# Two PSUM evictions per token tile of a delta-rule attention move from VectorE to ScalarE

**Trace summary.** One profiled execution on the slowest core, in us unless ns is written; L12 is line 12 of the kernel. 1 busy time (PEld: TensorE's weight loads), 2 busy tenths in 40 slices (PEclk: granted clock), 3 DMA queues, 4 the chain that ended last, 5 costly groups with the idle time before them and its releaser, 6 DMA issues.

```text
span 6452.1 us, 47894 instructions; the slowest of 8 cores (6410.5 to 6452.1 us)
## 1 busy us (share of the span) xinstructions
PE 2737.7 (42%) x14150; PEld 1361.0 (21%) x14344; DVE 3978.4 (62%) x4257; ACT 1064.5 (16%) x1295; POOL 198.7 (3%) x296
## 2 busy tenths in 40 slices
PE   0133333333333143535352467756776424444443
PEld 0022222222222021212121222222222212112121
DVE  0477777777777548383838354536545485765745
ACT  0221111211112100000000126601663000000000
POOL 0001100101110000000000000000000000000000
PEclk9955556555565576777675789979898767766766
DMA  7011111111111112222121100010001113121223
GB/s 126 19 38 39 39 36 39 38 39 38 36 36 37 28 60 80 64 80 64 57 87 36 40 12 1 1 40 14 1 1 46 52 47 96 48 70 46 72 63 119
DMA packets 278306, 303.94 MB, mean 47 GB/s; under 512 B 98202, under 2 KB 213658, under 8 KB 277794
## 3 DMA queue, kind: packets, MB, share of 16 engines
q1 hardware_dynamic: 258242, 236.33, 12.5%
q0 software_dynamic: 19808, 64.53, 4.3%
HBM read 266.15 MB, written 38.27 MB: 47 GB/s over the span
## 4 chain that ended last, share of the span: by engine, by line
DVE 52%; PE 25%; DMA 7%; issue 7%; ACT 5%; SPq 2%; DVEq 1%; another core or an unknown queue 0%; ACTq 0%; PEldq 0%; POOL 0%; POOLq 0%; PEld 0%
PE PS L1072 6%; PE PS L1068 5%; DVE bigB L1690 3%; DMA bigB<-wuT_scr 3%; ACT med L1667 3%; PE PS L322 2%; PE PS L1623 2%; DVE bigA L1187 2%; DVE bigA L1176 2%; DVE bigA L1189 2%; DVE bigA L1172 2%; DVE qcol L1122 2%; DMA bigA<-wdT_scr 2%; DVE bigB L816 2%; DVE bigA L1165 2%
## 5 line engine op out<-in xcount | busy, mean ns | idle before, releaser
L1667 ACT ACTIVATE med<-PS 128x1024 bf16<-128x1024 f32 x512 | 523.8, 1023 | 754.4 <-PE PS L1638 594.1
L1087 DVE TENSOR_TENSOR bigC<-PS,bigB 128x512 bf16<-128x512 f32 (+1 forms) x192 | 124.3, 647 | 774.0 <-ACT bigB L1080 770.7
L1080 ACT ACTIVATE bigB<-PS 128x512 bf16<-128x512 f32 (+1 forms) x192 | 107.8, 561 | 2184.4 <-PE PS L1072 2184.3
L322 PE MATMUL PS<-c_eye,bigA 128*128 128x128 bf16 (+1 forms) x1120 | 120.1, 280 | 793.9 <-DVE bigA L1203 329.9
L1638 PE MATMUL PS<-med 128*128 128x512 bf16 x976 | 312.4, 410 | 185.7 <-ACT med L1667 112.0
L1068 PE MATMUL PS<-bigB,med 128*128 128x512 bf16 (+1 forms) x744 | 281.3, 390 | 198.6 <-DMA bigB<-wuT_scr 198.6
L1022 PE MATMUL PS<-bigA,bigB 128*128 128x512 bf16 x920 | 268.6, 422 | 127.9 <-DMA bigA<-wdT_scr 89.7
L1072 PE MATMUL PS<-med 128*128 128x512 bf16 x768 | 307.4, 400 | 21.0 <-DVE xres L557 18.0
L322 PE MATMUL PS<-c_eye,bigB 128*128 128x128 bf16 (+1 forms) x608 | 59.6, 271 | 593.4 <-DVE bigB L1203 590.8
L1068 PE MATMUL PS<-med 128*128 128x512 bf16 x736 | 293.6, 399 | 1.0 <-DVE med L329 1.0
L1072 PE MATMUL PS<-bigB,med 128*128 128x512 bf16 (+1 forms) x768 | 290.8, 390 | 2.6 <-issue 1.7
(11 more groups left out here) (208 smaller groups left out, 6114.1 us busy)
## 6 DMA issues: line engine op xcount, KB each, us to landing
bigA<-wdT_scr SPq DMA_DIRECT2D x236, 256.0 KB, 2.9
bigB<-wdT_scr SPq DMA_DIRECT2D x116, 256.0 KB, 2.9
med<-wgT_scr SPq DMA_DIRECT2D x24, 1024.0 KB, 10.4
med<-wuT_scr SPq DMA_DIRECT2D x24, 1024.0 KB, 11.7
bigB<-wgT_scr SPq DMA_DIRECT2D x16, 1024.0 KB, 5.5
bigB<-wuT_scr SPq DMA_DIRECT2D x16, 1024.0 KB, 8.0
bigC<-wg POOLq DMA_DIRECT2D x44, 256.0 KB, 3.0
bigC<-wu POOLq DMA_DIRECT2D x44, 256.0 KB, 3.0
```

Source lines behind the costliest of these rows:

```text
L322: self.t(lambda t, sap=sap, i=i: t.transpose(self.bankb(bank)[0:prow, i * 128:(i + 1) * 128], sap, self.CST["eye128"][:]), inc=(i == n - 1))
L1667: self.s(lambda s, sb=sb, ptb=ptb: s.activation(out=ptb, in_=self.PS[:, sb * 512:(sb + 2) * 512], func=AF.Exp, scale=0.125), inc=True)
```

**Starting point.**

| | before |
|---|---|
| time, median of 2 runs | 6456.41 us (6442.84 to 6469.97) |
| profiled execution: time, span of the slowest core | 6453.65 us, 6452.1 us |
| PE, DVE, ACT busy over the span | 42%, 62%, 16% |
| a tile of `attn_a` (LN at 1018.35 to the next LN at 1135.55) | 117.2 us |
| DVE busy, operations in 1003 to 1120 us | 89.55 us, 117 |
| ACT busy, operations in 1003 to 1120 us | 20.88 us, 25 |
| PE busy, granted clock in 1003 to 1120 us | 38.96 us, 0.58 |

**Computes.**

```python
def _L0_attn_a_ref(out, W_write, W_read, W_beta, decay):    # out = layernorm(x)
    k = normalize(out per head of 128)
    v = out @ W_write.T
    beta = sigmoid(out @ W_beta.T)
    ...                                                     # A = inverse of a unit triangular matrix
    def step(S, inp):                                       # chunk after chunk
        v_new = v_i - kcd_i @ S
        o_i = k_i * de @ S + attn @ v_new
        S_new = chunk_total_decay * S + (k_i * dw).T @ v_new
    return out + o @ W_read.T

x = x + _L0_attn_a_ref(_layernorm(x), ...)
x = x + _L0_ffn_ref(_layernorm(x), w_gate, w_up, w_down)
x = x + _L0_attn_b_ref(_layernorm(x), Wqkv, Wo)
x = x + _L0_ffn_ref(_layernorm(x), w_gate, w_up, w_down)
```

**Modification.** The evictions of two transposes, of the normalized input (`s1`) and of the tile's output o, are issued on ScalarE in place of VectorE. `transpose8` has both branches already, and uses `self.s` for the one and `self.v` for the other.

```diff
@@ make_E, s1
                 self.transpose8([xn_t[:, c * 128:(c + 1) * 128] for c in range(8)],
-                                p, xnT_t, "vector")
-                eTok[("xnT", n)] = self.em.tok("vector")
+                                p, xnT_t, "scalar")
+                eTok[("xnT", n)] = self.em.tok("scalar")
@@ attn_a, behind the output o of a tile
             tok_oT = self.transpose8(
                 [slot(6, p)[:, c * 128:(c + 1) * 128] for c in range(8)], 1 - p,
-                slot(7, p), "vector")
+                slot(7, p), "scalar")
```

**Estimate beforehand.** VectorE's queue was taken to set the pace, busy 89.55 of 117 us a tile. 16 x (4.7 + 0.5) - 13 = 70 us, 1.1%, gave 6386 us, range 6345 to 6440.

**After the run.** New time over old: 0.9903, so faster.

| | before | after |
|---|---|---|
| time, median | 6451.21 us (11 runs) | 6389.91 us (12 runs) |
| ratio to before | | 0.9903, 95% interval 0.9875 to 0.9931 |
| span of core 0, the slowest in both profiles | 6452.1 us | 6391.6 us |
| first LN of the attention to its last (15 tiles) | 1660.9 us | 1585.7 us |
| last LN of the attention to the first of the feed-forward block (last tile, statistics, drain) | 238.9 us | 256.4 us |

The kernel is 1.0% faster. On core 0 the two stretches give 57.7 us of the span's 60.5 us; 3.7 us come ahead of the first LN, and 0.9 us is lost behind.

The account below looks back on a forecast made before the run.

Parts of the forecast that it names:

- The sum: Whole kernel: 16 tiles times (4.7 + 0.5) us gained, less 13 us in the drain, gives 70 us, 1.1%.
- The eviction of o: Copy of transposed o ahead of L917: VectorE loses 3.89 us idle, the 0.69 us copy and a 0.1 gap; 4.7 us a tile.
- The eviction of the input: Normalized input's copy ahead of the six-step loop: ends sooner, about 1021.5 against 1021.99; gains 0.5 us a tile.
- The moved weight items: 32 items of about 0.7 us go to the drain; those behind o at no net cost, the input's 16 cost 13 us.
- the drain's term: Drain behind the tiles: longer by about 24 us.
- Each tile was to be 6 us shorter: Attention tiles: each gets shorter by some 6 us.
- The strongest case against the forecast: VectorE's freed time becomes waits for the six steps' PE-ACT chain, 32 items paid in the drain: about 6475 us, no gain or slower.

**Why the prediction was right, and by how much its terms were off.**

The main cause: before, VectorE copied the transposed o only after the weight items (fill-in work that prepares the feed-forward weights) that stood ahead of it in its queue, so TensorE waited 7.4 us a tile for it ahead of the output product L917 (118.8 us over 16 tiles), and then VectorE itself sat idle about 3.9 us a tile for the product's first half. The copy on ScalarE starts 0.14 us behind the last transpose, and TensorE's wait ahead of the product is 26.8 us over all tiles. VectorE's waits for the product fell from 62.1 to 11.6 us. That it is the time of the copy, more than the engine, was shown by a kernel with both evictions still on VectorE and six weight items moved behind the copy: VectorE's work in the 15 tiles was the same (1260.4 and 1260.5 us), its waits for the product fell to 4.9 us, the tiles were 49.3 us shorter, and the whole took 6399.91 us (ratio 0.9916; the change has 0.9903).

The sum said 70 us; the medians differ by 61.3 us, the two stretches by 57.7 us. That the forecast of 6386 us lies only 4 us from the measured 6389.91 us is in part luck: it took the 70 us from 6456.41 us, the median of two runs, and over 11 runs the median before is 6451.21 us. Term by term:

- **The eviction of o was to bring 4.7 us a tile, 75 us.** With that eviction alone on ScalarE the kernel took 6386.89 us (ratio 0.9895), the two stretches of the attention and the drain 54.5 us less. 8.2 us of the gap are a wait at the barrier behind the attention, where the change itself waits 0.48 us. The mechanism was right, the term some 12 us too large even without that wait (62.7 us): it took away all 3.9 us of idle in each of 16 tiles, but with o's copy alone moved 11.8 of the 62.1 us stayed. The 50.3 us that went, and 16 copies and gaps of 0.8 us, make 63.1 us. In the change, 7.6 of the 11.6 us that stayed are the last tile's, in which VectorE has nothing else queued. Before, it stood idle there for 6.1 us too, first for the transposes of o and then for the product, so the copy's place in the queue mattered little.
- **The eviction of the input was to bring 0.5 us a tile and to cost 13 us in the drain, a loss of 5 us.** Alone on ScalarE it gave 6454.86 us, ratio 1.0004 (0.9977 to 1.0031). In the tiles VectorE had 20.7 us less of work and waited 20.1 us less for the transposes, but 25.4 us more for L807, the product in the inverse's loop. This was forecast from one tile's rows, and held. Not forecast were another 12.0 us of waits for the weights' DMA transposes. The tiles got 7.6 us shorter, the 0.5 us a tile of the forecast, and the rest of the attention 16.3 us longer, 8.2 of them the wait at the barrier.
- **The moved weight items were to cost the drain (what is left of them, emitted together behind the 16 tiles) 24 us, and the tiles were to give those behind o back in full, so that 13 us were lost.** From the last tile's residual update to the first LN of the feed-forward block it was 58.7 us and is 84.2 us, 25.5 us more with 29 operations and 20.7 us more of work on VectorE, so the drain's term had its size. With the items put back and both evictions on ScalarE, the stretch with the drain was 24.2 us shorter and the tiles only 5.7 us longer than in the change. Of the 18.0 us of work that came back, about 12 us fell into time in which VectorE would have waited. So having moved the items lost 18.5 us and not 13. Either those behind o did not move at no net cost, or those of the input cost more than 0.8 us each; the run does not part them.
- **Each tile was to be 6 us shorter; it was 5.0 us** (75.2 us over 15, some 15 us less than forecast). About 6 us of these 15 are the first term's: the waits for the product fell by 52.0 us in those tiles, not by 58. The sum also lacked a new wait: in those tiles VectorE now waits 8.2 us for DMAs of the weight preparation (6.3 us for its transposes, 1.9 us for its loads), where the trace before shows none. It is 1.7 us where only the order of the items changed, and 7.5, 12.0 and 9.0 us with o's copy moved, with the input's, and with both moved and the items put back. So it is larger wherever a copy is taken off VectorE; by what path is not shown.

The Trainium skill, "Perfetto Trace Analysis", section "Optimizing Scalar/DVE Operations", says that moving work to ScalarE may make sense where VectorE is saturated. The trace agrees for o and not for the input: both copies cost VectorE 0.69 us and ScalarE 1.01 us, both left a queue that was busy 89.55 of 117 us, and one gave 54.5 us while the other gave none.

The Trainium skill, "PSUM — Partial Sum Buffer", section "Engine vs sequencer instructions", calls VectorE's queue strictly first in, first out. The trace agrees: the transposes ended at 1101.86 us and the copy began at 1108.65 us, behind weight items that were queued ahead of it.

The strongest case against the forecast, in which all of VectorE's freed time turns into waits for the loop and the drain is paid in full (6475 us), is close to what happened to the input's eviction alone. It did not happen to o's: with o's copy alone moved, VectorE's waits for the loop's product L807 stayed at 43.0 us in the tiles (42.0 before). In the change's trace VectorE works through its queue from that copy to the next tile's transposes (1057 to 1090 us) without a wait for another engine.

One thing stays open. The reordered kernel's stretches are 50.0 us below before, those of o on ScalarE 62.7 us without the barrier's wait. The 12.7 us between them are the size of 16 copies and gaps of 0.8 us, but the moved items and slightly different places of the copy are in them too; no run parted these.

**What to carry to other kernels.**

On an engine that runs fill-in work between steps of a chain, ask first where in its queue the step stands that another engine waits for, and whether the engine later waits for that other in turn. An early place for a 0.7 us copy took over 3 us a tile of VectorE's idle time away, by either way of getting it: an idle engine (62.1 to 11.8 us over 16 tiles), or the fill-in work put behind it (62.1 to 4.9 us). Taking the same 0.7 us away just ahead of a wait that the chain ends was worth nothing in the whole time. Fill-in work should be left where such waits are: 26 items cost 5.7 us in the tiles here, and 24.2 us at the end.

**What was not expected.**

- A barrier can catch a queue of DMA transposes. In both kernels with one eviction moved, 16 weight items fewer stand in the tiles, and a batch of eight transposes (about 10 us) was issued just ahead of the barrier, for which VectorE waited 8.2 us. In the kernel before and in the change, with no items or 32 moved, the batch falls elsewhere (before, it is issued right behind the barrier, at 2122.55 us) and VectorE waits 0.48 us at the barrier. A single move can so look 8 us worse by itself than it is in company.
- A weight item is dearer in the drain than its work: with 26 of them put back into the tiles, the stretch with the drain had 18.1 us of work less and was 24.2 us shorter. Some 2.6 us of the difference are the gaps of 0.1 us between operations; the rest was not followed up.
